# Query and key preparation joined to the attention: feature rows spread through the score banks

## The diff under test

`prepare` stays for the linear attention alone, as `prepare_linear`. For the softmax attentions its work moves into the attention's block: the projections of queries and keys come out with the 128 features on the partitions and 512 tokens in a row, their three bf16 parts are made there, and each pair of heads is written to its slots by three matmuls with 0/1 matrices (`SEL`) that pick and repeat the features ("spread"), into a bank of the score ring, from which ScalarE copies it to `KT` or `QT`. Some spreads come before the schedule, the others are jobs of it, two at a time. `qa` and `qb` are gone: queries stay in `QT`, and the maxima of a group are turned as 12 columns ("rows") and stored in three rows of the queries by DMA, twice for each group. The feed-forward block's two norms are one normalisation with a joined factor; the once-normalised residual is made by GpSimd later. The maxima run 4 steps ahead of the exponentials in place of 5. The inputs are loaded in four parts, the score units of group 0 are ordered by part of the keys, and the constants that the attention doesn't need are set later.

```diff
 NQ = 4
-GAP = 5
+GAP = 4
 
 Q_PARTS = (0, 0, 1, 1, 0, 2)
 K_PARTS = (0, 1, 0, 1, 2, 0)
+SLOT_ROW = (0, 8, 16, 24, 40, 48)
+MROW = 32
 E1 = DH + 1
...
         first = len(units)
+        shapes = []
         for tt in range(CT):
             seen = (CT * b + tt + 1) * P if causal else T
             for part in range(-(-seen // UNIT)):
                 width = min(UNIT, seen - UNIT * part)
                 for pair in range(2):
...
     for k in range(len(units) - 1, 0, -1):
         at[k - 1] = min(at[k - 1], at[k])
-    first = [next(k for k, u in enumerate(units) if u[0] == i) for i in range(len(groups))]
...
+    begin = at[0]
+
+    early = [[(w, pair, c) for w in range(2 if c == 0 else 1) for pair in range(2)]
+             for c in range(1 if causal else CHUNKS)]
+    if causal:
+        rest = [(w, pair, c) for c in range(CHUNKS) for g in range(QUADS) for w in range(2) for pair in (2 * g, 2 * g + 1)]
+    else:
+        rest = [(0, pair, c) for g in range(QUADS) for c in range(CHUNKS) for pair in (2 * g, 2 * g + 1)]
+        rest += [(1, pair, c) for c in range(CHUNKS) for pair in range(PAIRS)]
+        rest = sorted(rest, key=lambda j: (j[2] if j[0] else 0, j[1] // 2))
+    rest = [j for j in rest if not any(j in e for e in early)]
+    duos = []
+    while rest:
+        one = rest.pop(0)
+        two = next((j for j in rest if j[1] // 2 != one[1] // 2), rest[0])
+        rest.remove(two)
+        duos.append((one, two))
+    sched, sent = [], 0
     for st in range(begin, len(steps) + 5):
         e = {"units": [k for k in range(len(units)) if at[k] == st], "jobs": []}
+        share = (3 * (st - begin + 1) + 1) // 2 if st < 0 else sent + 1
+        while sent < min(share, len(duos)):
+            e["jobs"].append(("spread", sent))
+            sent += 1
         for i, (b, g) in enumerate(groups):
-            if st == turn[i]:
-                e["jobs"].append(("qa", i))
             if st == start[i] - 2:
-                e["jobs"].append(("qb", i))
+                e["jobs"].append(("rows", i))
             if st == start[i + 1] + 2:
                 e["jobs"].append(("ctx", i))
         sched.append((st, e))
-    return keys, groups, start, steps, units, sched
+    assert sent == len(duos)
+    return keys, groups, start, steps, units, early, duos, sched
...
+    def sp_inputs(sp):
+        for c in range(CHUNKS):
+            sp.dma_start(X[:, CHUNK * c:CHUNK * c + CHUNK].rearrange("p (t d) -> p t d", d=D),
+                         x[0, CHUNK * c:CHUNK * c + CHUNK, :].rearrange("(t p) d -> p t d", p=P)).then_inc(s_x[c], 16)
...
+        sp.wait_ge(s_cst, n_cst)
+        for whole, halves in ((IDB, ID2), (MQK, MQK2), (MKQ, MKQ2)):
+            for g in range(2):
+                for i in range(2):
+                    sp.dma_start(halves[64 * g:64 * g + 64, P * i:P * i + P], whole[64 * i:64 * i + 64, :]).then_inc(s_half, 16)
+        sp.wait_ge(s_zero, 1)
+        sp.dma_start(xs.rearrange("(t p) d -> p t d", p=P), ZERO.rearrange("p (t d) -> p t d", d=D)).then_inc(s_slots, 16)
...
     def attention(causal):
-        s = phase_sems("attention", ("filled", "drained", "score", "max", "part", "minus", "pv", "kept", "rcp", "done", "zeros"))
-        keys, groups, start, steps, units, sched = attention_schedule(causal)
+        s = phase_sems("attention", ("st", "mv", "ve", "rstd", "xh", "turned", "xt", "qk", "a0", "r1", "a1", "a2k", "a2q", "vp", "vt", "u",
+                                     "filled", "drained", "score", "max", "part", "minus", "rows", "pv", "kept", "rcp", "done"))
+        keys, groups, start, steps, units, early, duos, sched = attention_schedule(causal)
...
         PR = [arena(2048 * i, 2048) for i in range(RP)]
-        QA = [arena(6144 + 512 * i, 2 * CHUNK, BF16) for i in range(2)]
-        QB = [arena(7168 + 512 * i, 2 * CHUNK, BF16) for i in range(2)]
-        CTX = arena(8192, 512)
-        CN = [arena(8704 + 512 * i, 512) for i in range(2)]
+        CTX = arena(6144, 512)
+        CN = [arena(6656 + 512 * i, 512) for i in range(2)]
+        MR = [arena(7680 + 256 * i, CHUNK, BF16) for i in range(2)]
+        PA = [[arena(8192 + 1024 * (3 * w + k), T, BF16) for k in range(3)] for w in range(2)]
+        XT = [arena(14336 + 512 * c, 512) for c in range(CHUNKS)]
+        RS1 = [[arena(16384 + 512 * (2 * w + p), 512) for p in range(2)] for w in range(2)]
...
+        def dve_stats(dve, c):
+            if causal:
+                dve.wait_ge(s_x[c], 16)
+            for i in range(CT * c, CT * c + CT):
+                dve.bn_stats(ST6[:, 6 * i:6 * i + 6], X[:, i * P:(i + 1) * P]).then_inc(s["st"], 1)
+            dve.wait_ge(s["st"], CT * (c + 1))
+            for i in range(CT * c, CT * c + CT):
+                dve.bn_aggr(MV[:, 2 * i:2 * i + 2], ST6[:, 6 * i:6 * i + 6]).then_inc(s["mv"], 1)
+
+        def pool_rstd(pool, c):
+            v = slice(CT * c, CT * c + CT)
+            pool.wait_ge(s["mv"], CT * (c + 1))
+            if causal:
+                pool.tensor_scalar(VE[:, v], var[:, v], 1e-5, None, ALU.add).then_inc(s["ve"], 1)
+            else:
+                pool.tensor_scalar(VE[:, v], var[:, v], 1.0 + 1e-5, 1e-10, ALU.mult, ALU.add).then_inc(s["ve"], 1)
+            pool.wait_ge(s["ve"], c + 1)
+            pool.tensor_tensor(RSTD[:, v], VE[:, v], MHALF[:, v], ALU.pow).then_inc(s["rstd"], 1)
+
...
+        def pe_project(pe, c):
+            pe.wait_ge(s["xt"], c + 1)
+            for w in range(2):
+                if c:
+                    pe.wait_ge(s["a0"], 2 * c + w - 1)
+                    pe.wait_ge(s["r1"], 2 * c + w - 1)
+                pe.matmul(bank(2 + w), W[:, D * (1 - w):D * (1 - w) + D], XT[c], start=True, stop=True).then_inc(s["qk"], 1)
+            for i in range(CT):
+                dst = bank(c % 2)[:, P * i:P * i + P]
+                if not causal:
+                    pe.matmul(dst, ONES[0:1, :], FBV[:, :], start=True, stop=False)
+                ins = pe.matmul(dst, XT[c][:, P * i:P * i + P], W[:, 2 * D:3 * D], start=causal, stop=True)
+            ins.then_inc(s["vp"], 1)
...
+        def act_first_part(act, c, w):
+            act.wait_ge(s["qk"], 2 * c + w + 1)
+            if causal:
+                act.copy(PA[w][0][:, chunk(c)], bank(2 + w)).then_inc(s["a0"], 1)
+            else:
+                act.activation(PA[w][0][:, chunk(c)], bank(2 + w), ACT.Identity, bias=FBQ[:, w:w + 1]).then_inc(s["a0"], 1)
+
...
+        def dve_left(dve, c, w):
...
+                    dve.wait_ge(s["a2k"], c - 1)
+            if causal:
+                dve.tensor_tensor(RS1[w][c % 2], bank(2 + w), PA[w][0][:, chunk(c)], ALU.subtract).then_inc(s["r1"], 1)
+            else:
+                dve.scalar_tensor_tensor(out=RS1[w][c % 2], in0=bank(2 + w), scalar=FBQ[:, w:w + 1], in1=PA[w][0][:, chunk(c)],
+                                         op0=ALU.add, op1=ALU.subtract).then_inc(s["r1"], 1)
+
+        def act_second_part(act, c, w):
+            act.wait_ge(s["r1"], 2 * c + w + 1)
+            act.copy(PA[w][1][:, chunk(c)], RS1[w][c % 2]).then_inc(s["a1"], 1)
+
+        def dve_third_part(dve, c):
+            dve.wait_ge(s["a1"], 2 * c + 1)
+            dve.wait_ge(s["r1"], 2 * c + 1)
+            dve.tensor_tensor(PA[0][2][:, chunk(c)], RS1[0][c % 2], PA[0][1][:, chunk(c)], ALU.subtract).then_inc(s["a2k"], 1)
+
...
+        def pe_spread(pe, jobs):
+            bank_free(pe, place[jobs[-1]])
+            for w, pair, c in jobs:
+                pe.wait_ge(s["a1"], 2 * c + w + 1)
+                if w:
+                    pe.wait_ge(s["a2q"], c + 1)
+                else:
+                    pe.wait_ge(s["a2k"], c + 1)
+            for k in range(3):
+                for j in jobs:
+                    w, pair, c = j
+                    r = slice(32 * (pair // 2), 32 * (pair // 2) + 32)
+                    ins = pe.matmul(SB[place[j] % 3], sel_[r, w, k, pair % 2, :], PA[w][k][r, chunk(c)], start=k == 0, stop=k == 2)
+                    if k == 2:
+                        ins.then_inc(s["filled"], 1)
+
+        def act_spread(act, j):
+            w, pair, c = j
+            act.wait_ge(s["filled"], place[j] + 1)
+            if causal:
+                act.wait_ge(s_slots, 16)
+            dst, src = KQ[w][:, pair, chunk(c)], SB[place[j] % 3]
+            if w:
+                act.copy(dst, src).then_inc(s["drained"], 1)
+            else:
+                act.activation(dst, src, ACT.Identity, bias=KONE[:, 0:1]).then_inc(s["drained"], 1)
+
...
+        def pool_residual(pool):
+
+            pool.tensor_scalar(VE[:, :], var, 1e-5, None, ALU.add).then_inc(s["ve"], 1)
+            pool.wait_ge(s["ve"], CHUNKS + 1)
+            pool.wait_ge(s["xh"], TILES)
+            pool.tensor_tensor(RSTD[:, :], VE[:, :], MHALF[:, :], ALU.pow).then_inc(s["rstd"], 1)
+            pool.wait_ge(s["rstd"], CHUNKS + 1)
+            for i in range(TILES):
```

(226 more changed lines are left out.)

339 lines of the change are left out of this document (144 added, 195 removed).

## The program it belongs to

```python
def attn_a(x, Wq, Wk, Wv, Wo):                       # causal
    Q, K, V = (proj(Wq), proj(Wk), proj(Wv))
    attn = jnp.einsum('bhqd,bhkd->bhqk', Q, K) * SCALE
    attn = jax.nn.softmax(jnp.where(causal, attn, -jnp.inf), axis=-1)
    return einsum('bhqk,bhkd->bhqd', attn, V) ... @ Wo.T

def ffn(x, ...):
    xn = _ln(x, ln1_g, ln1_b)
    q, k, v = jnp.split(xn @ Wqkv + bqkv, 3, axis=-1)
    attn = softmax(einsum('bqhd,bkhd->bhqk', q, k) / sqrt(dh))   # all keys
    x = x + (attn @ v) @ Wo + bo
    return x + experts(_ln(x, ln2_g, ln2_b))

x = x + attn_a(_layernorm(x), Wq, Wk, Wv, Wo)
x = x + ffn(_layernorm(x), ...)
x = x + linear_attention(_layernorm(x), ...)
x = x + ffn(_layernorm(x), ...)
```

## Baseline

| | |
|---|---|
| median of 3 runs (us) | 2553.22 (2551.01 to 2553.92) |
| the profiled execution (us) | 2556.06 |
| span of its trace (us) | 2554.3 |
| TensorE busy (us, share) | 2104.2, 82% |
| VectorE busy | 1918.0, 75% |
| ScalarE busy | 1688.9, 66% |
| GpSimd busy | 266.9, 10% |
| granted TensorE clock, mean | 0.915 |

### One profiled run, no edit

How to read it: one execution, slowest core, us unless ns; L and a number is a source line. 1 busy time by engine, 2 the same in 40 slices (tenths; PEclk the granted TensorE clock), 3 DMA queues, 4 the chain that set the end, 5 groups by cost and what they waited for, 6 DMA issues and landing times. The chain is left out here.

```text
span 2554.3 us, 40906 instructions
## 1 busy us (share of the span) xinstructions
PE 2104.2 (82%) x15163; PEld 791.3 (31%) x15163; DVE 1918.0 (75%) x2557; ACT 1688.9 (66%) x3276; POOL 266.9 (10%) x445
## 2 busy tenths in 40 slices
PE   2688989974699999999987859448999999999687
PEld 1443323223122222222214744422222222222266
DVE  4678888817899999999934458789999999996233
ACT  1376868862188888888883433216888888888533
POOL 2100000003000000000002135210000000000122
PEclk9699999996599999999997989658999999999888
DMA  3000000000000000000001100000000000000111
GB/s 102 1 2 1 1 1 2 1 1 1 1 1 1 1 1 1 1 1 1 1 1 45 53 23 1 1 1 1 1 1 1 1 1 1 1 1 1 38 48 52
DMA packets 32045, 25.23 MB, mean 10 GB/s; under 512 B 4429, under 2 KB 28026, under 8 KB 31866
## 3 DMA queue, kind: packets, MB, share of 16 engines
q1 hardware_dynamic: 29818, 18.58, 2.5%
q0 software_dynamic: 2048, 4.20, 0.5%
HBM read 14.71 MB, written 7.86 MB: 9 GB/s over the span
## 5 line engine op out<-in xcount | busy, mean ns | idle before, releaser
L643 DVE TENSOR_REDUCE MX<-PS 128x2 f32<-128x1024 f32 (+2 forms) x1344 | 1531.9, 1182 | 175.7 <-PE PS L579 133.2
L691 ACT ACTIVATE AR<-PS 128x512 f32<-128x512 f32 (+2 forms) x2688 | 1355.3, 589 | 210.5 <-PE PS L600 174.9
L600 PE MATMUL PS<-AR,KT 64*128 64x512 bf16 (+2 forms) x2688 | 815.5, 378 | 113.8 <-ACT AR L708 49.5
L579 PE MATMUL PS<-KT,AR 64*128 64x512 bf16 (+3 forms) x2688 | 854.2, 395 | 66.9 <-DVE MX L643 60.4
L616 PE MATMUL PS<-AR,V 128*9 128x512 f32 (+3 forms) x5376 | 685.4, 582 | 0.2
L600 PEld LDWEIGHTS PS<-AR,KT 64*128 64x128 bf16 x2688 | 205.3, 94 | 856.4 <-ACT AR L691 669.7
L579 PEld LDWEIGHTS PS<-KT,AR 64*128 64x128 bf16 x2688 | 194.4, 94 | 278.0 <-DVE MX L643 263.3
L708 ACT COPY AR<-PS 128x1024 bf16<-128x1024 bf16 x96 | 97.3, 1014 | 152.0 <-PE PS L635 151.9
L674 DVE RECIPROCAL RC<-AR 128x16 f32<-128x16 f32 x48 | 11.8, 245 | 160.4 <-ACT AR L705 160.4
L616 PEld LDWEIGHTS PS<-AR,V 128*9 128x9 f32 x5376 | 79.8, 88 | 148.4 <-issue 129.8
L682 POOL TENSOR_TENSOR XH<-AR,RC 128x128 f32<-128x128 f32 x48 | 19.4, 405 | 952.9 <-DVE RC L674 943.0
(11 more groups left out here) (179 smaller groups left out, 1616.9 us busy)
## 6 DMA issues: line engine op xcount, KB each, us to landing
QT<-in_L_ffn_W_dram SPq DMA_DIRECT2D x2, 2048.0 KB, 8.3
AR<-slot_in_dram SPq DMA_DIRECT2D x12, 256.0 KB, 4.1
slot_out_dram<-AR SPq DMA_DIRECT2D x48, 64.0 KB, 1.6
W2S<-in_L_ffn_W_dram SPq DMA_DIRECT2D x8, 256.0 KB
slot_in_dram<-AR SPq DMA_DIRECT2D x1, 1536.0 KB, 8.7
out_dram<-X SPq DMA_DIRECT2D x1, 1024.0 KB, 5.1
AR<-in_L_ffn_rW_dram SPq DMA_DIRECT2D x2, 256.0 KB, 8.7
slot_in_dram<-XH,AR POOLq DMA_INDIRECT x32, 2.2
```

The source lines that it names most:

```text
L579: ins = pe.matmul(dst, q, k, start=True, stop=not diagonal)
L600: ins = pe.matmul(dst[:, lo:CHUNK], k, q, start=True, stop=not diagonal)
L643: dve.tensor_reduce(mx_[:, i % 2, tt, 2 * pair:2 * pair + 2, part], src, AX.X, ALU.max).then_inc(s["max"], 1)
L691: act.activation(dst, SB[n % 3][:, lo:CHUNK], ACT.Exp, scale=SCALE).then_inc(s["drained"], 1)
```

## A guess before measuring

Inside the attention VectorE's maxima were taken as the bound, 495 of 540 us busy; in front, VectorE was full in the maxima. Terms: 80 + 50 - 20 + 50 = 160 us less, 2393 us, range 2330 to 2450.

## On the chip

Faster: a run takes 3.7% less time than it did.

The changed kernel takes 2460.37 us (median of 4 runs, 2450.47 to 2462.37) against 2553.39 before: a ratio of 0.963, 95% interval 0.9603 to 0.9657. That is 93 us less where 160 were forecast, and outside the range. The execution that the trace shows took 2450.47 us, span 2448.7 us; it is the fastest of the four, which lie up to 12 us apart. Lengths of stages are therefore compared between traces.

A forecast was written before the change was run, and what follows sets the result against it.

The forecast's parts named there:

- the stages in front of the two full attentions: Preparation and maxima before a full attention's first exponential: 40 us less, twice, 80 in the sum.
- the causal attention: First exponential at 65 us instead of 115; spreads in its steps give back about 20; copies leaving ScalarE gain 10.
- the steps of the full attentions: Inside each full attention, 32 ScalarE copies of 1.01 us leave, against about 0.6 us per group: 20 us less each.
- The stretch in front of the first exponential: Maxima before a full attention's exponentials: a step shorter, but 27 pairs of spreads between them; about 48 us instead of 46.
- The preparation of a full attention: Before the maxima: normalisation, slot copies and most PSUM copies leave VectorE, chunks flow through engines; 35 us instead of 77.
- the cap of the gain: Inside an attention, VectorE's idle time, 42 of 540 us, limits what the removed copies can give.
- The way to the other side: Maxima rows' copy and DMA hold first scores of 48 groups by 4 us: 192 us lost, 2585 us; given little chance.

## Review

### Why the forecast was too high: TensorE at the low clock took over in front

The direction was right, the size was not: 93 us less by the medians (105.6 between the traces) against 160 forecast, 2460.37 us against a range of 2330 to 2450. Between the traces, the stages in front of the two full attentions gave 8.3 us where 80 were forecast, the causal attention 41.3 where 40 were, and the steps of the full attentions 56.3 where 40 were.

**The main cause.** The preparation went from VectorE to TensorE, and TensorE ran most of it at its 1.2 GHz level (granted clock 0.61 and 0.64 over the two preparations, 0.50 behind them). Its work now sets the length of both stages in front of a full attention's first exponential. From the first maxima to the first exponential TensorE is busy 61.8 of 66.9 us at a granted clock of 0.50, 40.7 us of that in spreads (the matmuls with 0/1 matrices that write a pair of heads to its slots), and VectorE, full before, waits 23.0 us for its scores. With the scheduled spreads cut to one of their three matmuls, and every copy, bank and wait left, the stretch fell to 45.9 us, with VectorE busy 45.6 of it, and the kernel to 2406.34 us. With two more matmuls for each pair of spreads it grew to 87.9 us. So the stretch follows TensorE's work almost one to one (22 us of busy time for 21 us, up and down) until VectorE's maxima stop it. At the high level the same work might have hidden behind the maxima: six spread matmuls took 0.82 us at 1.00, in the run with an f32 product in front of each pair, and 1.46 us at 0.50, so I estimate 35 us in place of 61.8; no run shows it.

**The stretch in front of the first exponential, forecast at about 48 us in place of 46.** This is the term that failed first: it gave TensorE's matmuls no time. Measured were 66.6 and 66.7 us, about 19 us more, twice. The forecast named six matmuls at a low clock for each of 27 pairs of spreads, but priced only the ScalarE copies. The trace of before had a price: in that stretch TensorE ran 98 matmuls in 26.36 us at 0.50, 0.27 us each. 162 more at that price are 43.6 us, together 70 us, against 46 of maxima. Measured were 61.8 us busy (six spread matmuls in 1.46 us, 0.24 each).

**The preparation of a full attention, forecast at 35 us in place of 77.** Measured 54.6 and 52.5 us; the error is 18 to 20 us, twice. The forecast counted what left VectorE, whose busy time did fall from 57.4 to 17.6 us, and gave what came to TensorE no price. TensorE went from 30.6 to 48.1 us busy: projections of 14.7 us, 13.7 us of spreads, nearly all of them the ten early ones, whose matmuls run one after the other, 9.2 us of bias products, 9.1 us of values. With the bias products and two thirds of the early spreads left out, and nothing else changed, the preparation took 35.8 and 33.0 us. In that run and the one with a third of the scheduled spreads' matmuls, the two stages come to what the forecast had given them, 35.8 and 45.9 us for 35 and 48: the work on TensorE is what it missed.

The Trainium skill, in "TensorE: Matmul & The Clock Gate", section "Wait — 56ns, not 53.3ns?", gives 426.7 ns from start to start for back-to-back 512-column matmuls at the low level. The trace agrees within 0.02 us: twelve matmuls of the early spreads, at a granted clock of 0.50, took 5.30 us, 0.44 us each.

```profile
555.93 5.30 PE L575 MATMUL PS<-AR,SEL 32*128 32x512 bf16 x12
```

**The causal attention, forecast at 40 us less (50 less in front, 20 more from spreads in its steps, 10 less from the copies).** Measured 41.3 us less. The first exponential came at 69.1 us, forecast 65. The start gave 28.6 us, and not by the split loads alone: before, the first statistics waited 31.9 us for the end of the block of loads, in which SyncE issued transfers and copies of constants until 34 us; now they wait for the first quarter of `x`. What the split gave by itself was not tested. The joined preparation gave 29.6 us. The stretch of maxima cost 12.4 more; the rows look like those of the full ones (clock 0.50 from 43 to 75 us, TensorE busy 25.2 of the 26 us from 43 to 69), but no run tested it. The steps cost 4.5 more where 10 were forecast (20 for spreads, less 10 for the copies). So the sum was met in part by luck: the front gave 4 us less than forecast, and the steps cost 5 less.

**The steps of a full attention, forecast at 20 us less each.** Measured 28.3 and 28.0, so this term was too small by 8 us each and hid part of the miss in front. The mechanism held: with two copies of 1.01 us a group and their turns put back, the steps grew by 36 and 35 us. VectorE's idle time in front of the maxima went from 47.2 to 22.7 us; the forecast had named it as the cap of the gain.

**The way to the other side.** The forecast feared that the store of the maxima rows by DMA would hold the first scores of each group. In the steps of the second full attention no wait of TensorE's scores ends in a DMA; two steps of lead were enough.

### What to carry to other kernels

When work moves from one engine to another, price it on the new engine, at the clock that the profile shows for that stretch, and add it to what the engine does there already: six spread matmuls that took 0.82 us at a granted clock of 1.00 took 1.46 us at 0.50. TensorE was only 57% busy in this stretch before (26.4 of 46 us), and 162 small matmuls made it the limit. Copies on the way through a shared ring can cost more than their length: 30.4 us of copies, with 16.3 us of waiting and 18.6 us of turns on TensorE, lengthened the steps by 35 us.

### What the runs showed of the hardware

The granted clock did not follow TensorE's busy share alone. It stayed at 0.50 over the whole stretch with TensorE busy 57% (before), 92% (changed) and 96% (with bf16 products of all rows added), all of these bf16. It rose to 1.00 within the stretch when an f32 product of 128 rows went in front of each pair of spreads: after about 39 us in one attention and 14 us in the other, in which TensorE was busy 38.7 of 38.7 and 14.1 of 14.1 us.

The type f32 does not explain it by itself. In the changed kernel's first full attention the level rose at 653.3 us, behind the stretch, after bf16 matmuls only since 582 us and before the first f32 product with the values. In the run with the copies put back, 32 us at the end of the causal attention ran at 0.52, although f32 products with the values were 16.2 of TensorE's 29.4 busy us. The first three lines are of the changed kernel (two windows, then the first f32 product), the last of that run, from 480 to 512 us:

```profile
652.50:653.00 0.50, 0.50 (x4) 0.10 (x1) 0.50 (x1) 0.50 (x2) 0.00 (x0) 0.50 0.00 0
653.50:654.00 0.50, 0.50 (x7) 0.08 (x11) 0.50 (x1) 0.50 (x2) 0.00 (x0) 1.00 0.00 0
653.97 1.05 PE L666 MATMUL PS<-AR,V 128*9 128x512 f32 x8
...
L670 PE MATMUL PS<-AR,V 128*9 128x512 f32 x72 | 16.2, 990 | 0.0
```

What raises the level is left open; no run separates the added product's type from its length or from the idle time that it filled.

The level also differed between executions in a stage that no edit touched. The end of the causal attention is the same code in the run with the copies put back and in the changed kernel, but ran at 0.52 there and at 1.00 here and in the traces of the other four runs, and its last exponential came at 525 us in place of 513.8:

```profile
480.00:512.00 32.00, 29.43 (x110) 3.83 (x109) 0.25 (x1) 18.78 (x38) 0.41 (x1) 0.52 0.00 1
```

```profile
480.00:512.00 32.00, 26.35 (x189) 6.81 (x193) 0.25 (x1) 27.10 (x55) 0.40 (x1) 1.00 0.00 1
```

The first row is of that run, the second of the changed kernel: 38 exponentials and copies in place of 55 in 32 us. Such a fall is of the size by which the changed kernel's other runs (2458.9 to 2462.4 us) lie above the one traced. Their mean granted clock was 0.902 against its 0.906, which fits; where they lost it is not known, because they were not traced.
